# Graph attention on one core: segment sums by running scans, replaced by 0/1 products over tiles of 128 consecutive edges

## The chip, the cores and the metric

One NeuronCore of a Trainium2 chip runs the whole program. The metric is the device time of one execution in microseconds (us), median of three.

## The reference, cut to what matters

A graph has 12,500 nodes with 256 features and 200,000 edges, sorted by destination. An edge block with a node MLP comes first, then two graph attention layers, the first with 4 heads and the second with 1. Only the attention layers matter here:

```
def _gat_layer(x, src, dst, W, a_src, a_dst, b, heads, concat):
    n = x.shape[0]
    h = (x @ W).reshape(n, heads, -1)
    al_s = jnp.einsum('nhf,hf->nh', h, a_src)
    al_d = jnp.einsum('nhf,hf->nh', h, a_dst)
    e = jax.nn.leaky_relu(al_s[src] + al_d[dst], NEG_SLOPE)
    m = jax.lax.stop_gradient(jax.ops.segment_max(e, dst, num_segments=n))
    ex = jnp.exp(e - m[dst])
    denom = jax.ops.segment_sum(ex, dst, num_segments=n)
    alpha = ex / (denom[dst] + 1e-16)
    out = jax.ops.segment_sum(h[src] * alpha[:, :, None], dst, num_segments=n)
    out = out.reshape(n, -1) if concat else out.mean(axis=1)
    return out + b
```

All is float32. Self loops are added to each node outside of the edge list (in the kernel: in the stage behind each layer).

## The kernel before, in words

The stages run one after the other: `setup`, `edge_chains` (edge features), `node_mlp`, `attention` for layer 1, `close_first`, `attention` for layer 2, and a closing stage. Between two stages all engines meet.

`attention` gets a table in HBM with one row per node: 256 features h, H source scores, H destination scores, 264 floats or 1056 bytes. It has to leave, at the last edge of each destination, a row with the weighted sum of h, the sum of the weights and the maximum that these were taken against.

The edge list is padded to 128 x 1564. Partition p holds the 1564 consecutive edges from p*1564 on, so a segment runs along the free axis, and sums and maxima are running scans with a mask at each change of destination. 70 groups of columns go through: 67 of 23 columns and a taper of 12, 6 and 5. For a group:

- GpSimd issues one indirect gather per column (L169): 128 rows of the table by source node into `rows`, in one of three slots. For a group's slot it waits for the store of the group three before and for the first of the sums of the group two before (L164 to L166).
- VectorE adds source and destination scores (`z`, L276), applies the leaky ReLU, and scans forwards (L281) and backwards (L284) for the maximum.
- ScalarE takes the exponents (L217) and spreads the mask of equal destinations over 64 features (L209).
- VectorE multiplies each quarter of the features by the weights into PSUM, turned so that columns lie innermost (`turned`, L315), and scans it (`totals`, L325); ScalarE turns the result back into `rows` (L222). There are four quarters in a group.
- SyncE stores the group's rows to `sums_d` (L154), 24,288 bytes for each partition.

A segment that began in an earlier group goes on through carried values. One that crosses from a partition to the next is mended once at the end of the layer: the rows at the ends of partitions flow by a product with a 128 x 128 matrix into the first end of a segment in each partition (`flows`, `fix`), which is gathered from and scattered to `sums_d` (L175, L178). `prepare` (layer 1 only) makes masks and indices from the destinations, and `destination_scores` spreads the destination scores over the edges (scans of L264).

Of the kernel before, what the change touches and what calls it, by code (L numbers as in the profile page):

```python
# [13 lines left out]
P = 128  # L14
XF = 256
# [7 lines left out]
PARTS = 4  # L23
PD = XF // PARTS
# [3 lines left out]
class Shapes:  # L28


    def __init__(self, nodes, edges):
# [8 lines left out]
        for size in [GROUP] * (self.EA // GROUP - 1) + list(TAPER):  # L40
            self.groups.append(Group(self.groups, size))


class Group:


    def __init__(self, earlier, size):
# [4 lines left out]
        self.landed = 16 * (size + sum(g.size for g in earlier if g.slot == self.slot))  # L52

# [35 lines left out]
def attention(nc, s, layer, H, keep, dr, io):  # L89
# [3 lines left out]
    EA = s.EA  # L93
# [4 lines left out]
    groups = s.groups  # L98
    last = groups[-1]
    table, rows_out, first = dr[f"table{layer}"], dr[f"sums{layer}"], dr[f"first{layer}"]  # L100
    with stage(nc, f"attention{layer}") as (c, sem):
# [3 lines left out]
        ad = sb("ad_", [P, EA, H])  # L105
        own = sb("own_", [P, ROW])
        z = sb("z_", [P, GROUP, H])
        GH = GROUP * H
        zf = sb("zf_", [P, GH + H])
        carried_w = sb("carried_w_", [P, H])  # L110
        totals = sb("totals_", [P, PARTS, PD * (1 + GROUP)])
        mask = sb("mask_", [P, 2, PD * (1 + GROUP)])
        diag = sb("diag_", [P, H, P])
# [6 lines left out]
        turned = [pb(f"turned{i}_", 3 * 512) for i in range(2)]  # L120
        pB, pT = pb("pB_"), pb("pT_")
        pO = turned[0][:, 0:512]
        leaky = pB[:, 0:GROUP * H].rearrange("p (k h) -> p k h", h=H)
        fw = pB[:, P:P + H * GROUP].rearrange("p (h k) -> p h k", h=H)
        zm, fa = zf[:, 0:GH].rearrange("p (k h) -> p k h", h=H), zf[:, GH:GH + H]
        weights, fade = pT[:, 0:GH].rearrange("p (k h) -> p k h", h=H), pT[:, GH:GH + H]
        spare = rows[:, SLOTS - 1, :, :].rearrange("p k w -> p (k w)")
        nat, nat_prev = spare[:, 0:EA].bitcast(I32), spare[:, EA:2 * EA].bitcast(I32)
        lead, small = spare[:, 2 * EA:3 * EA], spare[:, 3 * EA:3 * EA + 4]
        lower = flows[:, 0, :]  # L130
        gath_in = [sem(f"gath_in{i}") for i in range(SLOTS)]
        stored = [sem(f"stored{i}") for i in range(SLOTS)]
        own_in, first_in, nat_in = sem("own_in"), sem("first_in"), sem("nat_in")
        ready, ends_ready, ends_spread, prepared = sem("ready"), sem("ends_ready"), sem("ends_spread"), sem("prepared")
        vec, zf_ready, w_ready = sem("vec_"), sem("zf_ready"), sem("w_ready")
# [22 lines left out]
        def _(p):  # L158
            p.indirect_dma_start(out=own[:, :], out_offset=None, in_=table,
                                 in_offset=bass.IndirectOffsetOnAxis(ap=keep["dst0"][:, 0:1], axis=0)).then_inc(own_in, 16)  # L160
            for g in groups:
                if layer == 1 and g.n == SLOTS - 1:
                    p.wait_ge(prepared, 1)
# [1640 lines left out]
```

## Time and profile before

| | us |
|---|---|
| median of 3 runs | 6075.3 |
| lowest and highest | 6068.9, 6097.4 |
| profiled execution, span | 6562.1 |
| its time beside the span | not listed |
| attention layer 1, in the span | 1616.6 to 3880.5 |
| attention layer 2, in the span | 4178.9 to 6399.2 |

The busy time of an engine over the span says only where to look; each stage has its own limit. The profiled execution is 486.8 us longer than the median of the runs, so a duration of a stage in the profile isn't that stage's share of the median.

### The profile page before, as it was taken

The numbers are of one execution on the slowest core, as the hardware profiler recorded it, in microseconds if no ns is written. First come the engines' busy times: TensorE is split into PE (matmuls) and PEld (weight loads), VectorE is DVE, ScalarE is ACT, GpSimd is POOL, SyncE is SP. The second block draws the span as 40 slices with busy tenths as digits, with TensorE's granted clock in tenths as the row PEclk, the third lists the DMA queues.
The fourth block names the chain that finished last, engine by engine and source line by source line (L and its number), as shares of the span: only waits on it lengthen the run. The fifth ranks groups of instructions, "written<-read, shape, count | busy, mean of one in ns | idle before, by whom it ended". The sixth has DMA issues, their size and how long they took to land. (4 is left out here: it accounts for less than half of the span.)

```text
span 6562.1 us, 34005 instructions
## 1 busy us (share of the span) xinstructions
PE 1517.2 (23%) x7221; PEld 1227.5 (19%) x7221; DVE 4637.8 (71%) x8166; ACT 3134.7 (48%) x2827; POOL 3961.5 (60%) x3935
## 2 busy tenths in 40 slices
PE   6776899997000000000000015300000000000000
PEld 4564688886000000000000004200000000000000
DVE  8998677776677777676777754576766666676765
ACT  7984222221455555455545533365545555555540
POOL 1330444443766666666666646777777777777756
PEclk9998899998555555555555557655555555555555
DMA  9998433333556555555555544465555555655549
GB/s 336 376 374 316 158 124 122 121 118 111 161 185 208 186 199 189 190 193 189 194 189 199 184 158 136 132 221 191 191 191 192 192 203 187 203 189 193 192 162 316
DMA packets 359088, 1292.02 MB, mean 197 GB/s; under 512 B 83248, under 2 KB 175472, under 8 KB 328848
## 3 DMA queue, kind: packets, MB, share of 16 engines
q1 hardware_dynamic: 168560, 761.20, 31.4%
q0 software_dynamic: 180320, 476.50, 24.6%
q10 hardware_dynamic: 10048, 52.70, 2.0%
q14 instruction: 123, 1.01, 0.0%
q8 instruction: 37, 0.61, 0.0%
HBM read 681.57 MB, written 608.52 MB: 197 GB/s over the span
## 5 line engine op out<-in xcount | busy, mean ns | idle before, releaser
L169 POOL DMA_INDIRECT rows<-table_d,k_src x3128 | 3102.1, 992 | 1307.3 <-issue 1024.6
L222 ACT ACTIVATE rows<-totals 128x1472 f32<-128x1472 f32 (+2 forms) x560 | 2068.0, 3738 | 1348.2 <-DVE totals L325 783.2
L325 DVE TENSOR_TENSOR_SCAN totals<-mask,turned 128x1536 f32<-128x1536 f32 (+2 forms) x560 | 1800.3, 3250 | 61.4 <-DMA g1b<-in_g_b 59.9
L187 PE MATMUL pB<-diag,k_ones 128*128 128x512 f32 (+1 forms) x4 | 2.9, 822 | 4440.2 <-DVE diag L351 4440.2
L315 DVE TENSOR_TENSOR turned<-rows,pT 128x1472 f32<-128x1472 f32 (+2 forms) x560 | 918.8, 1641 | 45.0 <-issue 45.0
L187 PEld LDWEIGHTS pB<-diag,k_ones 128*128 128x128 f32 x4 | 1.0, 313 | 4441.1 <-DVE diag L351 4441.1
L276 DVE TENSOR_TENSOR z<-rows,ad 128x92 f32<-128x92 f32 (+3 forms) x140 | 29.2, 208 | 679.1 <-DMA rows<-table_d,k_src 401.4
L1118 POOL DMA_INDIRECT lone_ea<-in_ea,k_gather x196 | 205.9, 1050 | 441.5 <-DVE mid_feat L1327 367.7
L743 PE MATMUL pH<-hT_pre,w1h 128*128 128x256 f32 x1568 | 412.1, 420 | 135.3 <-ACT hT_pre L621 108.6
L217 ACT ACTIVATE pT<-zf 128x96 f32<-128x96 f32 (+2 forms) x140 | 30.6, 219 | 802.7 <-issue 542.5
L1161 PE MATMUL pM<-fT,w1e 128*128 128x256 f32 x1568 | 363.4, 385 | 1.4 <-issue 1.4
L1217 PE MATMUL pM<-w,hid 128*128 128x256 f32 x1568 | 362.1, 384 | 2.1 <-issue 1.5
L743 PEld LDWEIGHTS pH<-hT_pre,w1h 128*128 128x128 f32 x1568 | 321.2, 211 | 211.0 <-ACT hT_pre L621 125.0
L687 POOL DMA_INDIRECT dst_rows<-in_dst,full_i x98 | 144.8, 1477 | 308.3 <-DVE full_i L802 280.4
L1217 PEld LDWEIGHTS pM<-w,hid 128*128 128x128 f32 x1568 | 295.8, 191 | 58.3 <-ACT hid L1229 16.7
L1161 PEld LDWEIGHTS pM<-fT,w1e 128*128 128x128 f32 x1568 | 292.6, 192 | 55.4 <-issue 19.0
L1233 ACT ACTIVATE root<-var 128x2 f32<-128x2 f32 x98 | 19.9, 203 | 567.0 <-DVE var L1286 397.9
L1456 POOL DMA_INDIRECT acc_c<-sums_d,k_gather x196 | 202.4, 1033 | 89.4 <-issue 58.1
L933 DVE SCALAR_TENSOR_TENSOR run<-run,joins,duo 128x96 f32<-128x96 f32 x783 | 243.0, 310 | 2.6 <-DMA rows_d<-run 1.8
L933 DVE SCALAR_TENSOR_TENSOR run<-run,parts_off,duo 128x96 f32<-128x96 f32 x783 | 242.8, 310 | 0.0
L209 ACT ACTIVATE mask<-k_same 128x1472 f32<-128x1472 f32 (+2 forms) x140 | 197.4, 1410 | 43.4 <-DVEq L257 32.9
L312 DVE TENSOR_SCALAR turned<-totals,pT 128x64 f32<-128x64 f32 x552 | 201.3, 365 | 0.0
(249 smaller groups left out, 3596.5 us busy)
## 6 DMA issues: line engine op xcount, KB each, us to landing
sums_d<-rows SPq DMA_DIRECT2D x134, 3036.0 KB
ea<-in_ea SPq DMA_DIRECT2D x98, 768.0 KB
rows_d<-run SPq DMA_DIRECT2D x97, 768.0 KB
pre_d<-pre ACTq DMA_DIRECT2D x49, 1024.0 KB
pre_in<-pre_d SPq DMA_DIRECT2D x49, 1024.0 KB
rows<-table_d,k_src POOLq DMA_INDIRECT x3128
hrow_c<-table_d SPq DMA_DIRECT2D x98, 256.0 KB
table_d<-g_rows SPq DMA_DIRECT2D x49, 264.0 KB
```

The source lines that it names most:

```text
L169: p.indirect_dma_start(out=rows[:, g.slot, k, :], out_offset=None, in_=table, in_offset=bass.IndirectOffsetOnAxis(ap=keep["src"][:, e:e + ...
L209: a.activation(laid(mask[:, g.n % 2, :], g.size)[:, :, 1:], held, ACT.Copy).then_inc(masked, 1)
L222: ins = a.activation(rows[:, g.slot, 0:g.size, q * PD:(q + 1) * PD], laid(totals[:, q, :], g.size)[:, :, 1:].rearrange("p d k -> p k d"), ...
L312: v.tensor_scalar(into[:, :, 0], laid(totals[:, q, :], size)[:, :, size], fade[:, h:h + 1], None, ALU.mult)
L315: return link.mark(v.tensor_tensor(into[:, :, 1:].rearrange("p d k -> p k d"), rows[:, g.slot, 0:g.size, q * PD:(q + 1) * PD], weights[:, ...
L325: v.tensor_tensor_scan(totals[:, q, 0:n], mask[:, g.n % 2, 0:n], turned[q % 2][:, 0:n], 0.0, ALU.mult, ALU.add).then_inc(summed, 1)
L743: mm = pe.matmul(pH[k % 4][:, 0:N2], w1h[:, i, k * P:(k + 1) * P], hT[:, n % 2, i, :], start=(i == 0), stop=(i == 1))
L933: v.scalar_tensor_tensor(out=run[:, g % BUFS, k, m, :], in0=before, scalar=by[:, e:e + 1], in1=duo[:, g % 2, m, k, :], op0=op0, op1=op1).t ...
L1118: g.indirect_dma_start(out=lone_ea[:, n % 2, t, i, :], out_offset=None, in_=io["ea"], in_offset=bass.IndirectOffsetOnAxis(ap=keep["gather" ...
L1161: mm = pe.matmul(pM1[kk][:, h * N2:(h + 1) * N2], w1e[:, i, cols], fT[:, at.par, i, :], start=False, stop=(i == 1), skip_group_check=True)
L1217: mm = pe.matmul(pM2[:, t * XF:(t + 1) * XF], hid[:, at.par, k, t * P:(t + 1) * P], w2[:, k, :], start=(k == 0), stop=(k == HC - 1), skip_ ...
L1456: g.indirect_dma_start(out=self.acc[:, n // PER % 2, j % self.CH, :], out_offset=None, in_=self.rows, in_offset=bass.IndirectOffsetOnAxis( ...
```

## The change

The edges are laid out in tiles of 128 consecutive ones: tile t holds edges 128t to 128t+127, one on each partition, and there are 1564 tiles in the same groups. A segment now runs down the partitions.

- The score of each edge is transposed by TensorE (heads and tiles onto partitions, the edge on the free axis), scanned forwards and backwards for the maximum in its tile, and transposed back. The masks for it (`off`) come from HBM.
- VectorE weighs the rows in place (`weigh`) and makes for each tile a 0/1 matrix (`pick`) with a one where an edge belongs to the segment that ends at an edge. TensorE multiplies it with the weighted rows: one product per tile, into one of six PSUM banks. ScalarE moves two tiles at a time to `outs`. SyncE stores 12 tiles at a time, rows of 1056 bytes.
- Nothing is carried from tile to tile or from group to group. Instead the tiles are joined afterwards in 13 blocks of 127, each with the old `flows` and `fix` steps: the last rows of the tiles are loaded from HBM (`load_tails`), the row of the block before is passed on (`carry_tail`), and GpSimd gathers and scatters the row to be fixed of each tile. The join of a block runs two groups after its last group; its fix gather stands before the gathers of the group four after, its scatter before those of the group seven after.
- A slot of `rows` is given back when TensorE has read it.
- Per layer 13 seed rows are gathered instead of one (`own`), and GpSimd has 13 fix gathers and scatters instead of one of each.
- `prepare` works on 13 x 128 columns and makes the end positions, the block flows and 13 heads.

The diff, cut to its core:

```
 class Group:
+        self.chunks = []
+        for at in range(0, size, CHUNK):
+            before = Chunk(before, self.first, at, min(CHUNK, size - at))
+            self.chunks.append(before)
+        self.pairs_end = before.pairs_end
...
         @block.gpsimd
         def _(p):
+            def gather_heads(b):
+                stored_upto(p, b.chunks)
+                p.wait_ge(blank_out, 16)
+                p.wait_ge(tails_in[b.n % 2], tails_landed(b))
+                if b.n:
+                    p.wait_ge(keep["sums_out"], 16 * (NB * (layer - 1) + b.n))
+                p.indirect_dma_start(out=fix[:, :], out_offset=None, in_=upto_block(b), ...)
+            def scatter_heads(b):
+                p.wait_ge(fixed, b.n + 1)
+                p.indirect_dma_start(out=upto_block(b), out_offset=..., in_=fix[:, :], in_offset=None)
+            def heads_before(n):
+                for b in blocks:
+                    if min(b.group + 4, last.n + 1) == n:
+                        gather_heads(b)
+                    if min(b.group + 7, last.n + 1) == n:
+                        scatter_heads(b)
...
+            for b in range(NB):
+                p.indirect_dma_start(out=seeds[:, b, :], out_offset=None, in_=table, ...)
             for g in groups:
-                if layer == 1 and g.n == SLOTS - 1:
+                if layer == 1 and g.n == 1:
                     p.wait_ge(prepared, 1)
                 if g.use:
-                    p.wait_ge(stored[g.slot], 16 * g.use)
-                    p.wait_ge(summed, PARTS * (g.n - SLOTS + 1) + 1)
+                    p.wait_ge(paired, groups[g.n - SLOTS].pairs_end)
+                heads_before(g.n)
                 for k in range(g.size):
...
         @block.tensor
+            for g in groups:
+                n = g.size
+                pe.wait_ge(z_ready, g.n + 1)
+                pe.transpose(pZ[0:H * n, :], zl[:, 0:H * n], keep["ident"][:, :]).then_inc(z_turned, 1)
+                pe.wait_ge(m_ready, g.n + 1)
+                pe.transpose(pM[:, 0:H * n], tops[0:H * n, :], ...).then_inc(m_turned, 1)
+                pe.wait_ge(picked, g.n + 1)
+                for ch in g.chunks:
+                    for k in range(ch.at, ch.at + ch.size):
+                        u = ch.pair + (k - ch.at) // 2
+                        if k % PIECE == 0:
+                            pe.wait_ge(weighed, g.pieces + k // PIECE + 1)
+                        if (k - ch.at) % 2 == 0 and u >= PAIRS:
+                            pe.wait_ge(evicted, u - PAIRS + 1)
+                        mm = pe.matmul(banks[u % PAIRS * 2 + (k - ch.at) % 2][:, 0:V], picks[:, g.n % 2, k, :],
+                                       rows[:, g.slot, k, 0:V], start=True, stop=True)
...
         @block.scalar
+                a.activation(weights[:, 0:H * n], zm[:, 0:H * n], ACT.Exp).then_inc(w_ready, 1)
+                a.activation(rows[:, g.slot, 0:n, XF:V]..., by_head(zm, n), ACT.Exp).then_inc(w_ready, 1)
+                for ch in g.chunks:
...
+                    for u in range(ch.pair, ch.pairs_end):
+                        a.wait_ge(paired, u + 1)
+                        a.activation(outs[:, ch.n % 2, j:j + m, 0:V], pO[u % PAIRS]..., ACT.Copy).then_inc(evicted, 1)
...
         @block.vector
+            def pick(g):
+                v.tensor_tensor(picks[:, g.n % 2, 0:g.size, :], count.unsqueeze(1).to_broadcast([P, g.size, P]),
+                                keep["endpos"][:, g.first:g.end].unsqueeze(2).to_broadcast([P, g.size, P]),
+                                ALU.is_equal).then_inc(picked, 1)
...
+            def weigh(g):
+                for k0 in range(0, g.size, PIECE):
+                    here = rows[:, g.slot, k0:k1, 0:XF].rearrange("p k (h d) -> p k h d", h=H)
+                    v.tensor_tensor(here, here, factors[:, k0:k1, :].unsqueeze(3).to_broadcast([P, k1 - k0, H, D]),
+                                    ALU.mult).then_inc(weighed, 1)
...
+            pick(groups[0])
             for g in groups:
-                maxima(g)
-                running_sums(g)
+                scores(g)
+                weigh(g)
+                if g is not last:
+                    pick(groups[g.n + 1])
+                for b in blocks:
+                    if min(b.group + 2, last.n) == g.n:
+                        join(b)
```

`PIECE` is 6, `PAIRS` 3, `CHUNK` 12 and a block has 127 tiles. In `pick` the counting operand and in `weigh` the factors lie in PSUM.

## Rows read from the trace of the kernel before

**Rows 1.** The page's first part: busy us, share of the span, instructions.
```profile
PE 1517.2 (23%) x7221; PEld 1227.5 (19%) x7221; DVE 4637.8 (71%) x8166; ACT 3134.7 (48%) x2827; POOL 3961.5 (60%) x3935
```

**Rows 2.** Windows: us, busy per engine, TensorE's granted clock, DMA share, GB/s.
```profile
0.00:500.00 500.00, 343.87 (x1405) 276.21 (x1406) 461.24 (x1503) 436.30 (x1023) 149.19 (x113) 0.92 0.96 363
...
1000.00:1500.00 500.00, 497.07 (x2652) 411.63 (x2651) 375.90 (x1226) 133.33 (x270) 221.65 (x217) 1.00 0.38 121
...
1616.60:3880.50 2263.90, 7.56 (x24) 5.20 (x24) 1626.59 (x2061) 1145.11 (x424) 1499.45 (x1567) 0.50 0.56 189
4178.90:6399.20 2220.30, 2.71 (x7) 1.85 (x7) 1507.25 (x1413) 1141.44 (x423) 1608.57 (x1567) 0.50 0.57 191
```

**Rows 3.** Timeline of GpSimd, start of layer 1: start us, duration us, instruction.
```profile
1637.96 3.15 POOL L169 DMA_INDIRECT rows<-table_d,k_src  x1 [0.31 <-issue]
...
1648.32 0.95 POOL L169 DMA_INDIRECT rows<-table_d,k_src  x1 [0.30 <-issue]
...
1660.85 0.95 POOL L169 DMA_INDIRECT rows<-table_d,k_src  x1 [0.30 <-issue]
```

**Rows 4.** Windows of L169 alone: us, GpSimd busy (instructions), clock, DMA share, GB/s.
```profile
1784.20:3799.00 2014.80, 1362.06 (x1438) 0.50 0.57 192
4211.50:4413.20 201.70, 152.62 (x162) 0.50 0.61 201
4413.20:6326.90 1913.70, 1415.78 (x1367) 0.50 0.58 194
```

**Rows 5.** Timeline of VectorE in layer 1.
```profile
1633.49 13.78 DVE L264 TENSOR_TENSOR_SCAN ad<-k_same,ad 128x1564 f32<-128x1564 f32 x4
...
1692.53 0.26 DVE L276 TENSOR_TENSOR z<-rows,ad 128x92 f32<-128x92 f32 x1 [7.80 <-DMA rows<-table_d,k_src]
...
1720.07 0.26 DVE L276 TENSOR_TENSOR z<-rows,ad 128x92 f32<-128x92 f32 x1 [3.69 <-DMA rows<-table_d,k_src]
...
2413.94 0.23 DVE L276 TENSOR_TENSOR z<-rows,ad 128x92 f32<-128x92 f32 x1
...
2439.81 0.23 DVE L276 TENSOR_TENSOR z<-rows,ad 128x92 f32<-128x92 f32 x1
```

**Rows 6.** Timeline of GpSimd, later in both layers.
```profile
2401.87 0.94 POOL L169 DMA_INDIRECT rows<-table_d,k_src  x1 [7.16 <-DMA pre_in<-pre_d]
...
3813.56 0.95 POOL L169 DMA_INDIRECT rows<-table_d,k_src  x1 [13.69 <-DVE totals L325]
...
3839.59 0.95 POOL L169 DMA_INDIRECT rows<-table_d,k_src  x1 [18.81 <-DMA sums_d<-rows]
...
5008.98 1.80 POOL L169 DMA_INDIRECT rows<-table_d,k_src  x1 [0.30 <-issue]
```

**Rows 7.** Groups by line and form: busy us, mean ns, idle before by releaser.
```profile
L222 ACT ACTIVATE rows<-totals 128x1472 f32<-128x1472 f32 x536 | 2042.5, 3858 | 1315.3 <-DVE totals L325 750.9 <-issue 283.9 <-DMA pre_in<-pre_d 280.5
...
L1610 ACT ACTIVATE grow_c<-pO_c 128x516 f32<-128x516 f32 x49 | 29.8, 608 | 0.0
...
L325 DVE TENSOR_TENSOR_SCAN totals<-mask,turned 128x1536 f32<-128x1536 f32 x536 | 1770.2, 3338 | 60.5 <-DMA g1b<-in_g_b 59.9 <-DVE turned L315 0.4
L315 DVE TENSOR_TENSOR turned<-rows,pT 128x1472 f32<-128x1472 f32 x536 | 902.9, 1685 | 45.0 <-issue 45.0
```

**Rows 8.** Timeline of TensorE at the end of layer 2.
```profile
6392.87 1.22 PE L197 MATMUL turned<-rows,flowsT 128*128 128x256 f32 x2 [0.37 <-ACT flowsT L230]
6393.89 0.42 PE L199 MATMUL turned<-rows,flowsT 128*128 128x1 f32 x2
```

**Rows 9.** DMA queues, 4450 to 6200 us: packets, MB, share of 16 engines.
```profile
q0 software_dynamic: 60153, 169.45, 32.5%
q1 hardware_dynamic: 7794, 167.93, 25.2%
```

**Rows 10.** Groups of GpSimd's lines, 1610 to 6400 us.
```profile
L178 POOL DMA_INDIRECT sums_d<-fix,k_head x2 | 2.0, 1000 | 15.9 <-DVE fix L370 15.9
...
L175 POOL DMA_INDIRECT fix<-sums_d,k_head x2 | 1.9, 948 | 47.0 <-DMA sums_d<-rows 47.0
```

More of the change, by code:

```diff
@@ L41, in __init__ @@
             self.groups.append(Group(self.groups, size))
+        self.NB = -(-self.EA // BLOCK)
+        self.blocks = [Block(self, n) for n in range(self.NB)]
 class Group:
@@ L52, in __init__ @@
         self.landed = 16 * (size + sum(g.size for g in earlier if g.slot == self.slot))
+        self.pieces = sum(-(-g.size // PIECE) for g in earlier)
+        before = earlier[-1].chunks[-1] if earlier else None
+        self.chunks = []
[3 more added lines that the diff above has]
+        self.pairs_end = before.pairs_end
+class Chunk:
+    def __init__(self, before, start, at, size):
+        self.n = before.n + 1 if before else 0
+        self.at, self.size, self.first = at, size, start + at
+        self.pair = before.pairs_end if before else 0
+        self.pairs_end = self.pair + -(-size // 2)
+class Block:
+    def __init__(self, s, n):
+        self.n, self.first = n, n * BLOCK
+        self.size = min(BLOCK, s.EA - self.first)
+        end = self.first + self.size
+        group = next(g for g in s.groups if g.end >= end)
+        self.group = group.n
+        self.chunks = next(ch for ch in group.chunks if ch.first + ch.size >= end).n + 1
+        even = self.size // 16 * 16
+        self.parts = [(a, b) for a, b in ((0, even), (even, self.size)) if b > a]
 @contextmanager
@@ L119, in attention @@
         fix = sb("fix_", [P, ROW])
[L120 to L127, printed above, removed]
@@ L192, in _ @@
-            mm.then_inc(flows_turned, 1)
-            pe.wait_ge(flows_copied, 1)
-            pe.wait_ge(rowed, 2 * len(groups))
-            ends = rows[:, last.slot, last.size - 1, :]
-            for h in range(H):
-                pe.matmul(pO[:, h * D:(h + 1) * D], flowsT[:, h, :], ends[:, h * D:(h + 1) * D], start=True, stop=True,
-                          skip_group_check=True)
-                mm = pe.matmul(pO[:, XF + h:XF + h + 1], flowsT[:, h, :], ends[:, XF + h:XF + h + 1], start=True, stop=True,
-                               skip_group_check=True)
@@ L237, in prepare @@
                 chain = Chain(v, ready)
-                same, off = keep["same"], keep["off"]
+                same, ident = keep["same"], keep["ident"]
+                lasts, firsts, cont, alone, edges, real = (small[:, m, :] for m in range(6))
                 v.wait_ge(nat_in, 32)
-                chain(v.tensor_tensor(same[:, :], nat, nat_prev, ALU.is_equal))
-                chain(v.tensor_copy(small[:, 0:1], nat[:, EA - 1:EA]))
-                chain(v.tensor_scalar(diag[:, 0, :], keep["ident"][:, :], small[:, 0:1], None, ALU.mult))
@@ L263, in destination_scores @@
-                for h in range(H):
-                    link(v.tensor_tensor_scan(ad[:, :, h], keep["same"][:, :], ad[:, :, h], 0.0, ALU.mult, ALU.add))
-            def before(g):
-                return rows[:, groups[g.n - 1].slot, groups[g.n - 1].size - 1, :]
-            def maxima(g):
+                v.wait_ge(first_in, 16 * NB)
+                v.wait_ge(seeds_in, 16 * NB)
+                by_edge = spread.rearrange("p (b e h) -> p b e h", b=NB, h=H)
+                link(v.tensor_copy(by_edge[:, :, 0, :], seeds[:, :, V:W]))
```

491 lines of the change are left out of this document (305 added, 186 removed).

## The prediction

> **What bounds the kernel now.** I read the page's totals, then the stages, then inside an attention layer the queue of GpSimd, because every other engine there waits for what it fetches. No engine fills the span [rows 1]. The head of the program is at its own limits: DMA is 0.96 busy in the first 500 us, and TensorE works 497 of 500 us later [rows 2]. The two attention layers take 2263.9 and 2220.3 us, 68% of the span, with TensorE nearly idle at 0.50 of its clock and DMA at 0.57 [rows 2].
>
> In a layer GpSimd issues 1564 row gathers (L169), one for each column of edges. From 1648.32 to 1660.85 us ten start 1.25 us apart, 0.95 us of work and 0.30 us of issue [rows 3]; over a clean stretch 161 of them take 201.7 us, 1.2528 us each [rows 4]. 23 make a group, 28.8 us, and a layer cannot be shorter than 1564 x 1.2528 = 1959 us. Is something else slower? VectorE's part of a whole group, from one z (L276) to the next without waiting for rows, is 2439.81 - 2413.94 = 25.9 us [rows 5]. At the start of layer 1 it does wait for gathers, 7.80 and 3.69 us [rows 5]. So by work GpSimd's issue comes first, VectorE is 10% behind it, and ScalarE behind both.
>
> But later the profiled layers don't keep that pace. Between 1784 and 3799 us 1438 gathers take 2014.8 us, and between 4413 and 6327 us 1367 take 1913.7 us [rows 4]. Issue alone would be 1801.5 and 1712.6, so 213.3 and 201.1 us are excess. In layer 1 it is one stop of some 7 us in each second group, as the 7.16; in layer 2 some gathers stretch, as the one of 1.80 us [rows 6]. The 414 us matter more than anything else here, because the new ring of slots might remove them.
>
> The median is 6075.3 us and the profiled span 6562.1, 486.8 longer (its own time beside the span is not listed). Where does the profiled execution lose that? Hardly in the head: it would have to be a part of the program that is already at DMA 0.96 or TensorE 497 of 500. The excess of 414 us is nearly the whole gap. I take it that runs without a profiler issue gathers back to back: 6562.1 - 414.4 = 6147.7, and the last 72 us (1.2%) may be spread anywhere. That is an inference; it is the hinge of the forecast.
>
> **The change, part by part.** *Sums on TensorE.* Gone are four L315 and L325 per group (4 x 1.685 + 4 x 3.338 = 20.1 us of VectorE) and ScalarE's four L222 (15.4 us) [rows 7]. New on VectorE: weighing 23 x 256 = 5888 elements, at L315's 1.14 ns 6.7 us; the picks, 2944 elements, 3.4 us; small score work about 2 us. That is 12 us beside 24 busy now. On ScalarE 12 evictions of at most 520 columns at the 0.61 us of L1610 [rows 7], 7.3 us, with exponents and copies about 9. All of it lies under 28.8 us of issue, so it is worth nothing in the sum. Without that cover it would be worth VectorE's 25.9 against 12.
>
> *TensorE.* Per group 23 float products with 128 weights and up to 260 columns. At half clock a product of 256 columns starts at 6392.87 and its successor at 6393.89 [rows 8]: 1.02 us, 23.5 us a group. At 2.4 GHz it is half, 11.7. Bounds 11.7 to 23.5; I take 13, since a TensorE this busy shows 0.9 to 1.0 in [rows 2]. In either case under the issue, hence 0.
>
> *The slots.* A slot comes free when TensorE has read it, not when VectorE, ScalarE and the store have ended. In the unprofiled steady state neither wait is met: 0, bounds 0 and -414 (the profiled excess). At the end of a layer it counts: now GpSimd waits 13.69 and 18.81 us before the last short groups [rows 6], and layer 2 has one of about the same size. Unprofiled I keep one per layer, -18.5 x 2 = -37.
>
> *Stores* go as rows of 1056 bytes instead of 24 KB. Per byte the gathers, which move such rows, hold DMA longer than the stores: 32.5% for 169.45 MB against 25.2% for 167.93 [rows 9]. Stores at the gathers' price give 65% at the present 31.9 us a group and 72% at 28.8. Hidden by the issue; 0.
>
> *Joins in 13 blocks, on the queue that bounds.* Each layer now gathers 13 seed rows (1 before), 13 rows to fix (1) and scatters 13 (1). All go through GpSimd's queue. The 12 more seeds stand ahead of group 0. Of the fixes, blocks 0 to 10 end in groups 5 to 60, so their gathers (4 groups later) and scatters (7 later) stand between groups of gathers; blocks 11 and 12 come after the last. That is 12 + 11 + 11 = 34 more issues a layer. A fix gather is 0.948 us of work and a scatter 1.000 [rows 10], like a row gather, so 1.2528 us with the issue gap: 42.6 us a layer, +85 us. What they wait for is early: the stores of the block were made three groups before, and the sum of the block is there three groups before the scatter. VectorE does wait in each join for the fix gather, which GpSimd issues only after the group after next, and TensorE and ScalarE behind it. But it has 28.8 - 16 us to spare, and the ring holds three groups, so no slot is late.
>
> *Preparation.* This is where VectorE reaches the bound. While the scans of L264 run from 1633.49 for 13.78 us [rows 5], gathers take 3.15 us instead of 0.95 [rows 3]. Group 0 lasts to 1660.85, 42.9 us instead of 28.8, so 14 us are lost. The new preparation has the same sort of instruction more often: two scans of 1664 (3.63 us each, scaled from 3.41), a comparison, a product and the flows (1.9 each), and four score scans of 3.63; held time 27 instead of 19 us. GpSimd loses 5 more. Group 1 also waits for `prepared`, which I put about 50 us after the start (5 us of loading, 25 for long instructions, 20 for small ones and the four rounds through TensorE), while GpSimd reaches it at 16 + 29 + 8 = 53. +8 us, bounds +3 and +35.
>
> The Trainium skill (page "SBUF — State Buffer", section "SBUF: two separate sides") says that VectorE and GpSimd share a pair of ports, held for a whole instruction when VectorE reads two tensors from SBUF. The stretched gathers agree. By that rule the weighing and the picks, whose second input lies in PSUM, cost the gathers nothing; if instead they locked the pair, the layers would grow by up to 10 us a group.
>
> Without the rule the rows say the same: 13.2 us of L325 a group, one input in PSUM and the output in SBUF, leave the gathers at 1.25 us [rows 4, 7].
>
> *The end of a layer.* Now the last group's five gathers start at 3839.59 [rows 6] and the layer closes at 3880.50 [rows 2], 41 us later. The new one adds behind it the join of block 11, whose fix gather comes after the last row gather (the two scatters waited 15.9 us for their joins, 8 us each [rows 10]), and block 12's load of tails behind the last store; the group's own work gets shorter. +9 a layer, +18, bounds 0 and +40.
>
> **Sum:** 85 + 8 - 37 + 18 = +74 us. Against the profiled execution without its excess 6148 + 74 = 6222; against the median, from which the smaller pace difference is already gone, 6075 + 74 = 6149. I forecast 6150 us (+1.2%), own range 6110 to 6195 from the bounds of the waits, the preparation and the tails. 0.5% is 30 us, about what a measurement of this kernel can tell from no change.
>
> **The rivals.** *A, faster: the stops are real in every execution.* Place: GpSimd before each second group (7.16 us), where it waits for VectorE's sums and the store of the slot. For it: the rows show it as a wait, and the new ring removes just that. Against it: VectorE's 25.9 us are below 28.8, layer 2 has the same excess with no such wait, and the first groups of each layer run free. Price: -414 - 13 (the other taper wait) beside +74, 5722 us; it decides as soon as more than 104 us of the excess are real. Chance 0.17, with everything between.
>
> *B, no measurable change.* Some 45 to 100 us of the excess is real, or the last wait is longer than I keep, and cancels the 34 issues: about 6075. Chance 0.12.
>
> *C, slower: TensorE's chain becomes the bound.* The scores of a group need two transposes behind the products of the group before, so between products lie about 5 us of VectorE, ScalarE and transposes. At half clock 23.5 + 5 = 28.5, and a join (8 us and its waits, each 5.4 groups) adds 2: 30.5 a group, 1.7 x 138 = +235 us beside +74, about 6385. For it: 0.50 clock throughout the layers now [rows 2]. Against it: the engine would be 80% busy, and at full clock the cycle is 19 us. Chance 0.08.
>
> **How the numbers follow.** My case 0.63, A 0.17, B 0.12, C with other slow surprises 0.08. The range 6000 to 6330 holds mine, B and a part of A and C, about 0.8. Slower by over 0.5% has 0.63 + 0.07 = 0.70, within 0.5% 0.13, faster 0.17.
>
> **What the changed profile would show.** Right: gathers 1.25 us apart, no wait at group starts, 68 more indirect DMAs in the layers, VectorE near 12 us a group. Wrong by A: each layer's time in runs without a profiler falls, which only the time can show, since the profiled excess may vanish for its own reasons. Wrong by C: a granted clock near 0.5 and L169 waiting for `paired`. Prediction fails too if the picks stretch gathers, or small DMAs hold them up.

## The result, and the profile after

| | median | runs | profiled span |
|---|---|---|---|
| before | 6075.28 us | 6068.92 to 6108.95, 5 runs | 6562.1 us |
| after | 6190.0 us | 6177.23 to 6222.75, 5 runs | 6221.0 us (its own time 6222.75) |

The changed kernel is slower: ratio 1.017, 95% interval 1.0131 to 1.0209. The forecast was 6150 us, 1.012. The head of the program, which no edit touches, ends at some 650 us in some profiles and some 685 in the others, and the times of every kernel here fall into two sets some 35 us apart, so medians of few runs shift by up to 35 us; where a few us matter I compare the lengths of the two attention layers instead, or executions of the same set, by which after is 116 and 120 us above before.

The page of the kernel after, parts 1 and 3 (beside [rows 1]; the queue lines give packets, MB and share of 16 engines):

```profile
PE 3463.8 (56%) x14189; PEld 2773.8 (45%) x14189; DVE 3177.0 (51%) x6538; ACT 1929.6 (31%) x4275; POOL 3940.0 (63%) x4009
...
q1 hardware_dynamic: 575780, 773.09, 37.0%
q0 software_dynamic: 183776, 486.23, 26.7%
```

The two attention layers of the kernel after, windows (us, PE, PEld, DVE, ACT, POOL busy, clock, DMA share, GB/s), beside [rows 2]:

```profile
1631.80:3719.30 2087.50, 1012.30 (x3627) 792.12 (x3627) 879.61 (x948) 553.11 (x1150) 1544.68 (x1605) 0.70 0.69 211
3985.10:6045.80 2060.70, 924.87 (x3372) 737.27 (x3372) 794.28 (x900) 519.19 (x1145) 1524.54 (x1603) 0.69 0.68 211
```

VectorE is down from 1626.59 to 879.61 us in layer 1, ScalarE from 1145.11 to 553.11, and TensorE up from 7.56 to 1012.30. All of that lies beside GpSimd, which has 38 instructions more, 36 of them DMAs. The groups of the kernel after by form (busy us, mean ns, idle before by releaser), beside [rows 7]:

```profile
L299 POOL DMA_INDIRECT rows<-table_d,k_src x3128 | 2985.5, 954 | 953.6 <-issue 951.8 <-PE pO L361 1.8
...
L507 DVE TENSOR_TENSOR rows<-rows,pB 128x1536 f32<-128x1536 f32 x408 | 691.5, 1750 | 70.2 <-ACT rows L392 70.2
...
L402 ACT ACTIVATE work<-pO 128x520 f32<-128x520 f32 x748 | 452.0, 604 | 533.5 <-PE pO L361 526.6
...
L478 DVE TENSOR_TENSOR work<-pB,k_endpos 128x2944 f32<-128x2944 f32 x134 | 431.1, 3217 | 9.0 <-ACT ad L386 9.0
```

The idle time before the row gathers is now issue and nothing else (951.8 of 953.6 us): the slots are as good as never late.

At first sight the layers became shorter, 2087.5 and 2060.7 against 2263.9 and 2220.3. But those lengths of before hold the 414 us of stops that the forecast took for a thing of that one execution. So the first experiment is before once more.

### The profile page after: what moved, and what is told of

It reads as the page before. It is cut to its first block and busy times, and to the rows that moved or that the text cites. A ratio compares the mean times of both kernels' runs of the same rounds, so it can differ in the third digit from the quotient of the medians.

```text
span 6221.0 us, 49245 instructions
## 1 busy us (share of the span) xinstructions
PE 3463.8 (56%) x14189; PEld 2773.8 (45%) x14189; DVE 3177.0 (51%) x6538; ACT 1929.6 (31%) x4275; POOL 3940.0 (63%) x4009
## 5 line engine op out<-in xcount | busy, mean ns | idle before, releaser
L299 POOL DMA_INDIRECT rows<-table_d,k_src x3128 | 2985.5, 954 | 953.6 <-issue 951.8
L361 PE MATMUL pO<-rows,work 128*128 128x260 f32 (+1 forms) x6256 | 1700.2, 441 | 382.9 <-issue 377.3
L361 PEld LDWEIGHTS pO<-rows,work 128*128 128x128 f32 x6256 | 1390.9, 225 | 659.0 <-issue 403.0
L402 ACT ACTIVATE work<-pO 128x520 f32<-128x520 f32 (+1 forms) x1632 | 940.1, 585 | 1058.9 <-PE pO L361 1052.0
L507 DVE TENSOR_TENSOR rows<-rows,pB 128x1536 f32<-128x1536 f32 (+1 forms) x544 | 881.7, 1682 | 70.9 <-ACT rows L392 70.9
L350 PE MATMUL pA<-k_ident,zl 128*92 128x128 f32 (+3 forms) x140 | 58.2, 416 | 1268.4 <-DVE zl L487 1268.4
L925 PE MATMUL pH<-hT_pre,w1h 128*128 128x256 f32 x1568 | 461.6, 458 | 120.2 <-ACT hT_pre L803 109.3
L391 ACT ACTIVATE pB<-zm 128x92 f32<-128x92 f32 (+3 forms) x140 | 30.9, 221 | 1580.6 <-DVE maxima L499 1580.6
L925 PEld LDWEIGHTS pH<-hT_pre,w1h 128*128 128x128 f32 x1568 | 359.8, 236 | 206.9 <-ACT hT_pre L803 127.1
L478 DVE TENSOR_TENSOR work<-pB,k_endpos 128x2944 f32<-128x2944 f32 (+2 forms) x140 | 438.1, 3129 | 9.0 <-ACT ad L386 9.0
```

Source lines behind the costliest of these rows:

```text
L299: p.indirect_dma_start(out=rows[:, g.slot, k, :], out_offset=None, in_=table, in_offset=bass.IndirectOffsetOnAxis(ap=keep["src"][:, e:e + ...
L361: mm = pe.matmul(banks[u % PAIRS * 2 + (k - ch.at) % 2][:, 0:V], picks[:, g.n % 2, k, :], rows[:, g.slot, k, 0:V], start=True, stop=True)
L402: a.activation(outs[:, ch.n % 2, j:j + m, 0:V], pO[u % PAIRS][:, :].rearrange("p (i f) -> p i f", i=2)[:, 0:m, 0:V], ACT.Copy).then_inc(ev ...
L478: v.tensor_tensor(picks[:, g.n % 2, 0:g.size, :], count.unsqueeze(1).to_broadcast([P, g.size, P]), keep["endpos"][:, g.first:g.end].unsque ...
L507: v.tensor_tensor(here, here, factors[:, k0:k1, :].unsqueeze(3).to_broadcast([P, k1 - k0, H, D]), ALU.mult).then_inc(weighed, 1)
L925: mm = pe.matmul(pH[k % 4][:, 0:N2], w1h[:, i, k * P:(k + 1) * P], hT[:, n % 2, i, :], start=(i == 0), stop=(i == 1))
```

## The experiments

Twelve runs. Their layers, from the windows of each profile (us), what is left of the span beside the two layers (rest), and their times:

| run | layer 1 | layer 2 | rest | ratio to before, 95% |
|---|---|---|---|---|
| before again | 2021.7 | 2003.6 | 2069.1 | 0.9986 (0.9958 to 1.0014) |
| before, 34 more gathers | 2073.9 | 2058.5 | 2069.2 | 1.0165 (1.0127 to 1.0203) |
| before, half the scans | 2018.6 | 1997.1 | 2066.8 | 0.9976 (0.9952 to 1.0001) |
| before, finer taper | 2020.6 | 2000.0 | 2072.1 | 0.9986 (0.9962 to 1.0011) |
| after | 2087.5 | 2060.7 | 2072.8 | 1.0170 (1.0131 to 1.0209) |
| after, no join DMAs on GpSimd | 2040.9 | 2003.5 | 2071.6 | 1.0032 (1.0007 to 1.0056) |
| after, fixes by SyncE | 2051.0 | 2012.5 | 2076.4 | 1.0057 (1.0030 to 1.0083) |
| after, blocks of 121 | 2083.8 | 2050.9 | 2042.8 | 1.0162 (1.0127 to 1.0197) |
| after, joins a group later | 2081.0 | 2051.2 | 2041.7 | 1.0177 (1.0142 to 1.0212) |
| after, 121 and later | 2083.7 | 2054.3 | 2079.4 | 1.0186 (1.0156 to 1.0217) |
| after, 121, later, finer taper | 2083.1 | 2050.4 | 2040.7 | 1.0144 (1.0114 to 1.0174) |
| after, 121 and earlier | 2075.4 | 2047.4 | 2033.0 | 1.0165 (1.0129 to 1.0200) |
| after, joins a group earlier | 2080.0 | 2049.5 | 2069.4 | 1.0171 (1.0135 to 1.0206) |

One thing must be taken out before a few us are read from it. Gathers were 1.2535 us apart in the profile of after, as in those of the 34 more gathers, of half the scans and of no join DMAs, and 1.250 to 1.2505 in all others of this table. The edits are not the reason: the first profile of before had 1.2528 in its clean stretch [rows 4], before again 1.2501, and they are one kernel. Over the 1598 issues of a layer 0.003 us are 4.8 us, so after counts as 2082.7 and 2055.9 beside the runs below it.

### Before once more

No edit.

> The kernel before, unchanged, profiled again. Theory (the 414 us of stops in the first profile belonged to that one execution): span near 6080 to 6150 us, row gathers of steady groups 1.25 us apart in both layers, no stop before each second group, and at most the waits of the taper. Rival (the stops are in every execution): span near 6560 again with the same stops. The time is that of before in either case.

Measured: 6074.6 us median of 10 runs, ratio 0.9986. Its layers, and windows of the gathers alone from group 1 to group 67 in both layers (compare [rows 2, 4]):

```profile
1630.10:3651.80 2021.70, 7.56 (x24) 5.21 (x24) 1624.28 (x2061) 1148.53 (x424) 1495.30 (x1567) 0.50 0.62 212
3917.10:5920.70 2003.60, 2.71 (x7) 1.85 (x7) 1506.88 (x1415) 1142.11 (x423) 1484.38 (x1567) 0.50 0.63 212
```

```profile
1674.60:3572.30 1897.70, 1435.22 (x1519) 0.50 0.64 215
3950.50:5848.40 1897.90, 1435.41 (x1519) 0.50 0.64 215
```

The same 1518 gathers, 1897.7 / 1518 = 1.2501 us each, with no stop in either layer. VectorE's work is the same to 3 us (1624.28 against 1626.59), so the amount of it is not what held the gathers in the first profile. The 414 us are gone, and the fast rival (A) with them. In fact the two layers are 459 us shorter than in the first profile: the 414 were counted in two windows only. The one wait left is that at the end of a layer:

```profile
3610.90 0.94 POOL L169 DMA_INDIRECT rows<-table_d,k_src  x1 [16.43 <-DMA sums_d<-rows]
```

### Before with the issues of after

```diff
+            more(12)          # gathers into a spare tile, ahead of group 0
             for g in groups:
+                if g.n % 3 == 2 and made[0] < 34:
+                    more(1)
```

> The kernel before with 34 further indirect gathers a layer on GpSimd's queue (12 ahead of group 0, 22 between groups; their rows are used by nothing). Theory (the layers are bound by GpSimd's issue, 1.2528 us a gather): 68 x 1.2528 = +85 us, ratio 1.014. Rival (GpSimd has slack, VectorE or the ring of slots is the bound): the 22 in the stream cost nothing, +0 to +30 us.

Measured: ratio 1.0165, span 6201.6 against 6094.4. The issues, with none of the new arithmetic, cost most of what the whole change costs: with the pace taken off 97 us, where after minus before again is 117. Of the 107 us, 85 are the issues and 10 the pace; of the 12 that remain 7.5 are the drain that is met again below, and most of the rest is one more wait of 3.0 us for a slot in the short groups of layer 2.

### Before with half the sums

```diff
+                if q >= 2:   # third and fourth quarter of a row are not summed
```

> The kernel before, with the third and fourth quarter of the features not summed: their turning, scan and ScalarE copy are cut to 64 elements, about 10 us of VectorE and 8 us of ScalarE less in each group of 23. Theory (hidden under GpSimd's issue): steady groups unchanged at 28.8 us, the time falls only at the ends of the layers, 0 to -50 us. Rival (VectorE's 25.9 us a group or the wait for the slot is part of the time): -2 us a group or more, -280 us and beyond.

Measured: 0.9976. The 1518 gathers from group 1 to group 67 took 1902.9 and 1903.0 us, 1.2536 each, with no wait between them. Half of the dearest work on VectorE and ScalarE is worth 8 and 12 us in the two layers once 5 us of pace are taken off this run's, at their ends. It was hidden, as the forecast had it, and so is what the change takes away.

### After without the joins' DMAs on GpSimd, and with only the seeds

```diff
-                p.indirect_dma_start(out=fix[:, :], ... heads[:, b.n:b.n + 1] ...)
+            sp.dma_start(fix[:, :], rows_out[b.n * P:(b.n + 1) * P, :])     # both kernels
-                p.indirect_dma_start(out=seeds[:, b, :], ... dst0[:, b:b + 1] ...)
+            sp.dma_start(seeds[:, :, :], table[0:NB * P, :]...)             # the first alone
```

> The kernel after, with the 13 seeds of a layer and the 13 rows to fix fetched, and the 13 fixed ones stored, by plain DMAs of 128 consecutive rows from SyncE in place of indirect ones on GpSimd (so other rows than the right ones are used; all joins are still computed). Theory (issue on GpSimd's queue): 34 issues a layer less in the stream and 13 + 4 fewer ahead and behind, -85 to -100 us against after, so about +15 to +30 us against before. Rival (the joins' own work or the new preparation is the cost): stays at +90 us or more against before.

Measured: 1.0032, some 19 us, within the +15 to +30 expected. All joins are still computed, so 1.4 of the 1.7% are GpSimd's 39 DMAs of the joins, with what they make the end of a layer wait, and not the arithmetic on the other engines. The edit moves the DMAs in time as well: SyncE fetches the rows of a join directly behind its tails, not three groups later. How much of the gain at the ends is due to that was not tested.

> The kernel after with the 13 row gathers and 13 scatters of the joins taken from GpSimd's queue: SyncE moves 128 consecutive rows with plain DMAs instead (other rows than the right ones, so the joined rows differ; every join is still computed). The 13 seed gathers stay on GpSimd. It splits what the run without any of GpSimd's join DMAs gave (1.7% down to 0.3%). Theory (each costs one issue of 1.25 us in the stream): 22 of them stand between row gathers in a layer, 2 x 22 x 1.2535 = 55 us, and the end of a layer changes by a few us at most: 6135 us, 1.008, so the seeds hold 2 x 15 = 30 us. Rival (the seeds at the start are the dearer part, since the gathers there are stretched by VectorE's preparation): 1.011 or more. Rival (the fixes cost more than an issue, by waits that the queue has behind them): 1.005 or less.

Measured: 1.0057. Layers 2051.0 and 2012.5 against 2082.7 and 2055.9: 31.7 and 43.4 us less, 75 in all. 22 of the 26 DMAs a layer stand between row gathers, 55 us in both layers. The other 20 come at the ends: from the last row gather to the close it is 53.4 and 37.8 us, against 59.9 and 53.1 in after, with the drain (below) hidden. The ratio lies between the theory's 1.008 and the 1.005 of the rival by which the fixes cost more than an issue; the ends, which the theory took for a few us, make the difference. Between this run and the one without the seeds lie 13 issues a layer, 16 us; with the pace taken off the latter, its layers are 15 and 14 us below these. The two ratios, 0.25% apart with 0.25% to either side of each, are too coarse for that.

### Before with a finer taper

```diff
-TAPER = (12, 6, 5)
+TAPER = (16, 12, 9, 6, 3)      # and one whole group fewer
```

> The kernel before with its last two whole groups and the short ones (23, 12, 6, 5) cut as 16, 12, 9, 6, 3 instead; same 1564 gathers, two groups more. Theory (GpSimd's wait of 16 us for the slot of the last whole group, with VectorE behind by then, is a real cost of before's end, which the kernel after got rid of and spent again on joins): with groups that shrink step by step VectorE keeps up and has 3 columns left at the last gather; the wait shrinks to some 5 us and the end by 4 more, 2 x 15 = 30 us: 6045 us, 0.995. Rival (VectorE's fixed work for two more groups and SyncE's stores eat it): 1.000. Rival (the wait moves to the other short groups): 1.000 to 1.003.

Measured: 0.9986, layers 2020.6 and 2000.0 against 2021.7 and 2003.6. The theory is false. The wait of 16 us turned into three that sum to 14, and the layer ended where it had. GpSimd's wait near the end and the 36 us behind its last gather hang on one chain, that of VectorE's work on the last groups: from the scores of the last whole group to the join VectorE, in layer 1, stands idle for over 1 us only once (2.7 us in before again, 2.6 here). Cutting the wait alone doesn't bring the end of that chain forward. So the 37 us that my sum took off for this wait were not there to be had as such.

### Where block 11's join stands

The end of layer 1 in the kernel after, timeline of GpSimd (start us, duration, instruction, idle before), and under it VectorE's first instruction of group 69:

```profile
3659.44 0.95 POOL L299 DMA_INDIRECT rows<-table_d,k_src  x1 [0.31 <-issue]
...
3671.25 0.95 POOL L270 DMA_INDIRECT fix<-sums_d,k_heads  x1 [10.86 <-DMA tails<-sums_d]
...
3682.30 1.00 POOL L275 DMA_INDIRECT sums_d<-fix,k_heads  x1 [10.10 <-DVE fix L531]
...
3697.93 0.97 POOL L270 DMA_INDIRECT fix<-sums_d,k_heads  x1 [14.63 <-DMA tails<-sums_d]
...
3709.42 1.00 POOL L275 DMA_INDIRECT sums_d<-fix,k_heads  x1 [10.52 <-DVE fix L531]
3720.06 0.97 POOL L1637 DMA_INDIRECT acc_c<-sums_d,k_gather  x1 [9.64 <-POOLq L102]
```

```profile
3682.05 0.19 DVE L485 TENSOR_TENSOR z<-rows,ad 128x20 f32<-128x20 f32 x1
```

And the same end in before again:

```profile
3615.90 0.95 POOL L169 DMA_INDIRECT rows<-table_d,k_src  x1 [0.30 <-issue]
3637.13 0.94 POOL L175 DMA_INDIRECT fix<-sums_d,k_head  x1 [20.28 <-DMA sums_d<-rows]
3648.01 1.00 POOL L178 DMA_INDIRECT sums_d<-fix,k_head  x1 [9.94 <-DVE fix L370]
3652.55 0.96 POOL L1456 DMA_INDIRECT acc_c<-sums_d,k_gather  x1 [3.54 <-POOLq L67]
```

60 us from the last row gather to the close at 3719.3, against 36 in before. I read it as two joins in series with the last group between them (group 69's scores begin at 3682.05, 18 us later than they could behind its last gather at 3659.44), and expected 23 us a layer back from taking block 11's join out.

```diff
-BLOCK = P - 1
+BLOCK = 121      # block 11 ends in group 63, not 66; still 13 blocks
```

> The kernel after with blocks of 121 tiles in place of 127: still 13 blocks, but block 11 now ends in group 63 instead of group 66, so its join lies inside the stream of groups and only block 12's comes after the last row gather. Nothing else changes: the same 34 more issues a layer. Theory (the two joins in series at the end are the term that I forecast at +9 a layer and that came out at +24): in the profile of after the last row gather is at 3659.44, the scatter of block 11 at 3682.30 and the gather of block 12 at 3697.93; without block 11 there the scores of the last group start at once, and the layer closes some 23 us earlier. 2 x 23 = 46 us: 6144 us, 1.010 of before. Rival 1 (the end is set by the last group's own chain and its stores of 1056-byte rows, joins or not): 1.017, as after. Rival 2 (only block 11's gather and scatter issues leave the end, some 6 us a layer): 1.015.

Measured: 1.0162. Layer 1 is 1 us longer than 2082.7, layer 2 is 5 us shorter than 2055.9. My theory was wrong. VectorE and GpSimd near that end:

```profile
3598.56 0.16 DVE L520 TENSOR_TENSOR new<-fix,top 128x4 f32<-128x4 f32 x1 [8.35 <-DMA fix<-sums_d,k_heads]
...
3606.28 0.32 DVE L485 TENSOR_TENSOR z<-rows,ad 128x92 f32<-128x92 f32 x1
```

```profile
3624.59 0.94 POOL L299 DMA_INDIRECT rows<-table_d,k_src  x1 [6.66 <-PE pO L361]
...
3659.81 0.97 POOL L270 DMA_INDIRECT fix<-sums_d,k_heads  x1 [27.97 <-DMA tails<-sums_d]
```

In the join VectorE waits 8.35 us for its gathered rows, because GpSimd issues that gather only behind group 66's rows. So group 66 is scored at 3606.28, some 9 us late (in the kernel after its scores begin 4.8 us behind its last gather), and from then on all are late: even a slot is (6.66). The join left the end and came back as lateness. What carries the lateness on is TensorE: it turns group 67's scores only behind the products of group 66, which take 12.51 us, and VectorE waits for that:

```profile
3624.53 0.41 DVE L492 TENSOR_TENSOR_SCAN upto<-off,pA 48x128 f32<-48x128 f32 x1 [6.05 <-PE pA L350]
```

```diff
-                    if min(b.group + 2, last.n) == g.n:
+                    if min(b.group + 3, last.n) == g.n:      # on VectorE, TensorE, ScalarE
                         join(b)
```

> The kernel after with each join on VectorE, TensorE and ScalarE one group later (behind group b+3 instead of b+2); the indirect DMAs stay where they are. In the stream the row gather of a join is then issued well before VectorE asks for it; at the end of a layer the last group's scores, products and stores come ahead of block 11's join. Theory (two joins in series make the end, and the last group's 10 us stood between them): the last group's chain goes beside the wait for block 11's rows, some 10 us a layer earlier: 6170 us, 1.014. Nothing in the stream, since no gather waited for a join there. Rival (the joins' waits on VectorE do slow the stream, the 15 us that the issue count doesn't explain): 1.011. Rival (a later join delays the gathers or scatters behind it): 1.017 or more.

Measured: 1.0177, what the last rival had (1.017 or more); layers 1.7 and 4.7 us below 2082.7 and 2055.9, where I had expected 10.

> The kernel after with both edits: blocks of 121 tiles, and each join a group later. With blocks of 121 alone the end got only some 3 us shorter a layer, not 23: block 11's join stood behind group 65, VectorE waited 8.35 us in it for its gathered rows, and the scores of group 66 began only behind it, 9 us late, which the short groups then carried to the end. Theory (what a join near the end costs is its wait for its gather, which holds back the groups behind it, and the last group's chain with one join behind it is the rest): with the join a group later its rows are there, no group is late, and after the last row gather stand only group 69's chain (about 18 us), the load of the last rows (3), one join (12) and the close (9.5), 43 us in place of 60 and 53: 12 us a layer below the kernel after, so 1.0125 to 1.014 of before and a layer 1 of about 2071 us at the pace of 1.251 us a gather. Rival (TensorE and the stores set the end whatever the joins do): as the two edits alone, 1.016 to 1.018, layer 1 of 2081 to 2084 us.

Measured: 1.0186, layers 2083.7 and 2054.3: the rival, not the theory. VectorE's wait for the rows is gone indeed. What line 520 waited for, in the kernel after and in this one (us, times):

```profile
  DMA fix<-sums_d,k_heads: 216.9, 24
```

```profile
  DMA fix<-sums_d,k_heads: 1.8, 1
```

but the join now stands behind group 66's products on TensorE, and group 67 is scored at 3658.71 in place of some 3646:

```profile
3651.39 0.16 DVE L520 TENSOR_TENSOR new<-fix,top 128x4 f32<-128x4 f32 x1
3658.24 0.43 DVE L531 TENSOR_TENSOR fix<-fix,pO 128x260 f32<-128x260 f32 x1 [4.41 <-PE pO L321]
3658.71 0.24 DVE L485 TENSOR_TENSOR z<-rows,ad 128x48 f32<-128x48 f32 x1
```

The same result says something of the stream: 215 us of waiting in the joins went away, and between the first gathers of groups 1 and 67 it is 1930.7 and 1928.4 us, where after, with one issue fewer there, has 1930.2 and 1926.1 with the pace taken off. So those waits had cost nothing. With blocks of 127 and the joins a group later the wait fell to 1.8 us as well, and that stretch is 1933.3 and 1926.3.

> The same with the finer taper as well (last groups of 16, 12, 9, 6, 3 in place of 23, 12, 6, 5). Theory (the end is the chain behind the last gather, and each group in it has a fixed round of scores, transposes and store): two more groups give nothing, 3 columns in place of 5 save 1 to 2 us: within 5 us of the run before it. Rival (the amount of work behind the last gather counts): 5 us a layer faster.

Measured: layers 2083.1 and 2050.4, 0.6 and 3.9 below the run before it. Its ratio of 1.0144 is lower by more than that, since most of its executions had the short head. No gain from the taper here either.

So these placements gave nearly the same end. What did they share? In each, block 11's join fell on the last whole group or on the short ones. The timelines of the run with blocks of 121 alone price the slack: a whole group that starts late, from its scores on VectorE (3606.28) to the transpose of the next group's scores on TensorE (3624.15), takes 17.9 us, and 28.8 us are there for it, 11 to spare. A group of 12 columns took 12.0 of its 15.0, one of 6 took 8.4 of 7.5: none. Then moving the join up by one more group should help where moving it down did not.

```diff
-                    if min(b.group + 4, last.n + 1) == n:    # gather of the rows
+                    if min(b.group + 3, last.n + 1) == n:
-                    if min(b.group + 2, last.n) == g.n:      # join; loads of tails likewise
+                    if min(b.group + 1, last.n) == g.n:
```

> The kernel after with blocks of 121 tiles and each join a group EARLIER than in the kernel after (tails loaded behind group b's stores, join behind group b+1, gather of the rows ahead of group b+3, carried tail after group b+2). Theory (a join near the end costs what it makes the next group late, and a whole group can make up only some 11 us, the short ones nothing: in the run with blocks of 121 alone group 66, the last whole one, was scored 10 us late, and the lateness stayed to the end): block 11's join now makes group 65 late, and group 66 makes it up; the last group's chain ends 9 us earlier than there. Layer 1 of 2074 us and layer 2 of 2043 at 1.251 us a gather, against 2081 to 2084 and 2050 to 2054 in the three runs that only moved it: 1.013 to 1.015 of before. Rival (the end does not depend on where block 11's join stands, as four runs so far have it): 2082 and 2051, 1.016 to 1.018. Rival (the earlier gather makes GpSimd wait for the tails in each join): slower than the kernel after.

Measured: layers 2075.4 and 2047.4, where the theory had said 2074 and 2043 and the rival 2082 and 2051. VectorE in layer 1:

```profile
3574.09 0.32 DVE L485 TENSOR_TENSOR z<-rows,ad 128x92 f32<-128x92 f32 x1
...
3597.88 0.32 DVE L485 TENSOR_TENSOR z<-rows,ad 128x92 f32<-128x92 f32 x1 [10.50 <-DMA rows<-table_d,k_src]
```

Group 65 starts late behind the join, as group 66 did with blocks of 121 alone; but group 66 waits for its rows again (10.50), so the lateness has been made up. Layer 1 agrees with the theory; layer 2 stands between the two. The ratio, 1.0165, can't tell them apart within its interval. Compared within the sets of the short and of the long head, the run is 95 and 102 us above before, 1.0156 and 1.0167, above the theory's 1.013 to 1.015 and around the lower end of the rival's 1.016 to 1.018; blocks of 121 alone are 109 above it in both. So the time fell, by less than the theory had.

> The same move with the blocks of 127 of the kernel after: block 11 ends in group 66, so its join stands behind group 67 and its gather ahead of group 69, inside the short groups. Theory: the short groups have no slack, so a join there costs the same as one behind group 68, 11 us and its wait: layers as in the kernel after at 1.251 us a gather, 2083 and 2056, within 4 us. Rival (every join earlier is better, since block 12's then follows sooner): 8 us a layer less.

Measured: layers 2080.0 and 2049.5, 2.7 and 6.4 below 2082.7 and 2055.9. But 5.4 us of that is the close itself, which was shorter than the 9.64 of the kernel after. Neither the theory nor its rival had that; without it the layers are within 3 us of the kernel after, as the theory said, though the 6.4 us as measured lie nearer the rival's 8:

```profile
3713.41 0.97 POOL L1637 DMA_INDIRECT acc_c<-sums_d,k_gather  x1 [4.27 <-POOLq L102]
```

and in before with 34 more gathers it was longer than in before again:

```profile
3704.58 0.97 POOL L1471 DMA_INDIRECT acc_c<-sums_d,k_gather  x1 [7.45 <-POOLq L67]
```

Behind a layer's last scatter GpSimd drains, and all engines wait for it at the barrier (L102, L67). Idle before the next stage's first gather: 3.54 us in before again, 9.64 in after, 7.45 in before with 34 more gathers, 4.27 here. With this part set aside, after minus before again is 2 to 3 us at a layer's end, not 8. Where SyncE does the fixes, GpSimd has drained 3 to 5 us behind its last row gather, long before the last join ends, so there the drain is hidden.

No version beat the kernel before; the nearest, the finer taper, can't be told from it.

## Why the prediction was right, step by step

The sign, the cause and nearly the size: 6150 us forecast, 6190.0 measured, inside the own range of 6110 to 6195 but only 5 us from its end. That it lies inside is luck in part: the tail of the layers alone came out beyond its own bounds, as shown below, and nothing in the sum had room for that but the bounds of other terms.

**The hinge held.** I had taken the 414 us of stops for a thing of the profiled execution alone. Before again has none. This decided the sign: with the stops real, the forecast would have been 5722.

**The issues, +85.** 34 a layer. Between groups 1 and 67 the kernel after has 22 of them. Its windows of the gathers alone:

```profile
1697.00:3631.80 1934.80, 1443.82 (x1518) 0.71 0.70 216
4034.30:5965.00 1930.70, 1439.91 (x1518) 0.70 0.70 216
```

1934.8 - 1897.7 = 37.1 and 1930.7 - 1897.9 = 32.8. Of each, 22 x 1.2535 = 27.6 are the issues and 4.6 the pace. 4.9 and 0.6 us are left over, which I had not forecast. The trace has their place: 20 row gathers of layer 1 take 1.01 to 1.45 us, 4.0 us above 0.951 in all, and 4 of layer 2 take 0.4 us more. Each of them lies beside a short VectorE instruction of a join or of the scores, most of which read two tensors from SBUF, as here:

```profile
2091.76 1.41 POOL L299 DMA_INDIRECT rows<-table_d,k_src  x1 [0.30 <-issue]
```

```profile
2091.67 0.68 DVE L513 TENSOR_TENSOR diag<-k_ident,tails 128x512 f32<-128x512 f32 x1
```

**The preparation, +8.** From a layer's start to group 1's first gather: 65.2 and 49.2 us, against 44.5 and 33.4. Less the 15.0 of 12 seeds that is 5.7 and 0.8, together 6.5. The rows have the stretched issues that [rows 3] had, under VectorE's scans of 3.62 us. GpSimd at the start of layer 1 of after:

```profile
1638.98 2.41 POOL L289 DMA_INDIRECT work<-table_d,k_dst  x1 [0.30 <-issue]
...
1644.20 3.81 POOL L289 DMA_INDIRECT work<-table_d,k_dst  x1 [0.30 <-issue]
...
1653.49 3.29 POOL L289 DMA_INDIRECT work<-table_d,k_dst  x1 [0.30 <-issue]
```

```profile
1643.63 3.62 DVE L425 TENSOR_TENSOR_SCAN rows<-k_same,rows 128x1664 f32<-128x1664 f32 x1
```

Products and weighing left the gathers at 0.954 us (L299): the rule of the Trainium skill (page "SBUF — State Buffer", section "SBUF: two separate sides"), that an instruction of VectorE with two inputs in SBUF holds the ports that it shares with GpSimd for its whole length, agrees with this trace, where the weighing and the picks have their second input in PSUM and the instructions beside the stretched gathers mostly don't.

**The end of a layer, -37 and +18, was the step that failed.** This term was mis-sized. From group 67's first gather to the close it is 87.5 and 80.8 us in after, 79.5 and 72.3 in before again: +8.0 and +8.5, together +16.5 where the two terms gave -19. The wait that I subtracted as -37 was worth 16.0 and 15.0 us on GpSimd (27.6 and 27.7 us from group 67's first gather to the last row gather, against 43.6 and 42.7), and the tail behind the last row gather, forecast at +18 with bounds 0 and +40, grew by 24.0 and 23.4, together +47. Two things were wrong in it. I subtracted a wait of 18.5 a layer as if the end of the layer would follow it; the finer taper speaks for wait and tail being one chain. And I gave +9 to block 11's join, whose cost in series is 10 to 12 us, with a last group behind it; besides, the drain grew by 6.0 us a layer, for which nothing in the profile of before could have given me a number.

**The sum again:** 85.2 issues, 6.5 preparation, 5.5 left over in the stream, 16.5 ends and 3.7 in the other stages make 117 (with 9 of pace 126.6, the distance of the two spans, 6221.0 - 6094.4). The medians are 114.7 us apart. Of the 43 us between 117 and my 74, 35.5 are the ends.

**What was hidden stayed hidden.** Weighing 3 x 1.750 + 1.480 = 6.7 us a group (forecast 6.7), picks 3.2 (3.4), evictions 0.60 (0.61), TensorE 1700.2 us of products / 136 groups' worth (3128 tiles / 23) = 12.5 (13, bounds 11.7 to 23.5), DMA share 0.70 in the stream (0.65 to 0.72). The granted clock was 0.70 on average and not the 0.9 to 1.0 that I took it for: it changes inside each group, 0.50 from 2015 to 2025 us while TensorE mostly waits, 1.00 from 2030 to 2035 while it multiplies. In the 5 us from 2030, at 1.00, it starts 12 products, and in those from 2055, at 0.54, 7, so 0.42 and 0.71 us each; the 1.02 us that I read off [rows 8] for half clock was too dear, and so was the price of rival C. The row gathers waited for TensorE 1.8 us in all, so C had no ground. VectorE's wait in the joins, 216.9 us in all, was there as forecast and cost nothing.

## What to carry to other kernels

When one engine's issue sets the pace, count a change's instructions on that queue one by one first: here they were 85 of 117 us, and 747 us less work for VectorE in layer 1 was worth nothing. Run the unchanged kernel a second time with a profile before believing idle time that makes its span longer than its median. Near the end of a stage look whether a wait and the tail behind it are one chain, as here, and whether the slack of whole groups can still take up the lateness that a serial step causes.

## What the hardware showed that I had not expected

- One execution of before had stops and stretched gathers of 414 us in both layers, and in before again the same instructions ran with none. What caused them is not known; it wasn't more work on VectorE or ScalarE, whose busy times are the same to 4 us.
- The pace of the gathers was 1.250 to 1.2505 us or 1.2535 for a whole execution, whatever the kernel, the first profile of before aside. What sets it is not known.
- GpSimd's drain behind the last scatter of a layer took 3.2 to 9.2 us, and where SyncE did the fixes it was over 3 to 5 us behind the last row gather. The number of its DMAs alone does not set it: 1603 a layer gave 9.1 to 9.2 us in six kernels and 3.9 to 4.0 in one, with the joins a group earlier. What does stays open.
